# Expert stages with x laid out block-diagonally, left products over 128 partitions and three row buffers

**Profile.** The page is one execution under the profiler, slowest core; times in us unless marked ns, Lnnn a source line. Parts: engine busy times, 40 slices in busy tenths (PEclk is TensorE's granted clock), DMA queues, the critical chain, the costliest instruction groups (busy, mean ns, idle before and its releaser), DMA issues. The chain is left out here.

```text
span 2606.0 us, 93559 instructions
## 1 busy us (share of the span) xinstructions
PE 1886.8 (72%) x40582; PEld 1355.9 (52%) x40582; DVE 1682.9 (65%) x2734; ACT 981.6 (38%) x1207; POOL 788.2 (30%) x1277
## 2 busy tenths in 40 slices
PE   6976649999999889866777766345464567677773
PEld 4642225555554466655666655345464456566563
DVE  5556658888888465346666664478888556656643
ACT  2233228777777712223333332121221233333331
POOL 4125621222111331222333322264544222222211
PEclk9979869999999989867777777577787577778775
DMA  1006932222222010033333332100000244444422
GB/s 74 0 1 227 321 108 75 75 74 75 75 72 69 11 29 0 1 131 132 130 135 132 133 133 86 53 1 1 1 0 1 71 159 141 140 141 141 166 83 83
DMA packets 107611, 226.74 MB, mean 87 GB/s; under 512 B 8978, under 2 KB 76211, under 8 KB 98931
## 3 DMA queue, kind: packets, MB, share of 16 engines
q0 software_dynamic: 27648, 134.23, 14.6%
q1 hardware_dynamic: 78514, 86.30, 10.2%
q10 hardware_dynamic: 1088, 0.66, 0.1%
HBM read 179.21 MB, written 41.94 MB: 85 GB/s over the span
## 5 line engine op out<-in xcount | busy, mean ns | idle before, releaser
L829 DVE TENSOR_REDUCE mlaa_mx<-mlaa_maxp 128x1 f32<-128x512 f32 (+2 forms) x640 | 412.5, 686 | 74.0 <-PE mlaa_maxp L949 66.4
L777 ACT ACTIVATE mlaa_probs<-mlaa_expp 128x1024 f32<-128x1024 f32 x320 | 328.9, 1029 | 93.7 <-PE mlaa_expp L949 93.0
L1310 PE MATMUL moe_big<-moe_Bu,moe_xT 32*32 32x64 f32 x8192 | 144.6, 305 | 137.1 <-issue 125.8
L1919 PE MATMUL window_oT<-ident,window_weighed 128*128 128x128 f32 x768 | 105.8, 309 | 147.2 <-DVE window_weighed L2140 147.2
L1310 PEld LDWEIGHTS moe_big<-moe_Bu,moe_xT 32*32 32x32 f32 x8192 | 124.6, 142 | 154.0 <-issue 151.5
L1363 PE MATMUL moe_y<-moe_Bd,moe_Ad 64*32 64x32 f32 x8192 | 124.2, 219 | 93.2 <-issue 90.9
L1003 PE MATMUL mlaa_sump<-mlaa_probs,mlaa_v_aug 128*32 128x512 f32 (+3 forms) x2048 | 190.3, 444 | 0.0
L1919 PEld LDWEIGHTS window_oT<-ident,window_weighed 128*128 128x128 f32 x768 | 104.0, 224 | 148.9 <-DVE window_weighed L2140 76.0
L1403 PE MATMUL moe_misc<-moe_hT,router_downT 64*64 64x64 f32 x4096 | 158.7, 325 | 15.4 <-issue 12.8
L1733 ACT COPY moe_Bu<-moe_big 128x1024 f32<-128x1024 f32 x64 | 64.8, 1012 | 277.2 <-PE moe_big L1310 277.2
L1363 PEld LDWEIGHTS moe_y<-moe_Bd,moe_Ad 64*32 64x32 f32 x8192 | 111.3, 129 | 108.0 <-issue 105.6
(11 more groups left out here) (273 smaller groups left out, 4129.9 us busy)
## 6 DMA issues: line engine op xcount, KB each, us to landing
mlaa_QS<-mla_q SPq DMA_DIRECT2D x64, 256.0 KB, 2.8
mlaa_KS<-mla_k SPq DMA_DIRECT2D x64, 256.0 KB, 3.0
mla_q<-mlap_qpart SPq DMA_DIRECT2D x16, 384.0 KB, 2.6
mla_k<-mlap_kpart SPq DMA_DIRECT2D x16, 384.0 KB, 3.3
x<-in_L_attn_x SPq DMA_DIRECT2D x8, 512.0 KB, 8.5
mla_q<-mlap_qpart SPq DMA_DIRECT2D x16, 256.0 KB, 2.8
mla_q<-mlap_qspare SPq DMA_DIRECT2D x16, 256.0 KB, 2.8
mla_k<-mlap_kpart SPq DMA_DIRECT2D x16, 256.0 KB, 3.5
```

The costliest lines, as they stand in the source:

```text
L777: nc.scalar.activation(probs[s % 2][:, u, :], exp_ps[exps.buf[f"E{u}", s]][:, :], ACT.Exp)\
L829: nc.vector.tensor_reduce(out, max_ps[maxs.buf[f"M{u}", s]][:, :].rearrange("p (n k) -> p n k", n=n), AX.X, ALU.max).then_inc(max_free, 1)
L1310: mm = nc.tensor.matmul(z[to:to + 32, q % 2, n % 8, :], xT[rows, n, :], Bu[rows, k, n, :], start=True, stop=True)
L1919: mm = nc.tensor.matmul(oT_ps[t // 4][:, t % 4, :], weighed[o % 3][:, t, :], ident[:, :], start=(o == 0 and t in (t0, 4)), stop=(o == WKEY ...
```

**Old kernel.**

| | us |
|---|---|
| median of 3 runs | 2600.06 (2599.66 to 2602.24) |
| the profiled execution, own time | 2607.82 |
| the profiled execution, span | 2606.0 |
| busy over the span: PE, PEld, DVE, ACT, POOL | 1886.8, 1355.9, 1682.9, 981.6, 788.2 |
| busy from 1325 to 1390 us, 65 us inside the first expert stage: PE, PEld, DVE, ACT, POOL | 48.35, 40.91, 41.92, 21.82, 20.68 |
| busy from 2210 to 2275 us, 65 us inside the second one | 46.45, 39.36, 39.39, 21.48, 17.29 |

**Reference program.**

```python
def kmoe(x_flat, W_router, A, B, scale, bias, d_in1, d_in2, d_out1, d_out2, top_k):
    logits = x_flat @ W_router.T
    vals, idx = jax.lax.top_k(logits, top_k)
    probs = jax.nn.softmax(vals, axis=-1)
    xs = x_flat.reshape(-1, d_in1, d_in2)
    Ag = A[idx]
    Bg = B[idx]
    Y = jnp.einsum('nkoi,nij,nkpj->nkop', Ag, xs, Bg)
    out = jnp.einsum('nkop,nk->nop', Y, probs).reshape(-1, d_out1 * d_out2)
    return out * scale + bias

h = kmoe(x_flat, W_up, A_up, B_up, scale_up, bias_up, 32, 32, 64, 64, 2)
h = jax.nn.gelu(h, approximate=False)
y = kmoe(h, W_down, A_down, B_down, scale_down, bias_down, 64, 64, 32, 32, 2)
```

**Patch.** The up product on the right took x as 32x32 blocks, four quarters and two experts for each row. Now x is spread by a matmul with 0/1 rows so that each quarter of the partitions holds what it needs, transposed in two halves, and written by ScalarE, with a mask of zeros and ones, as 64x64 blocks with zeros off the diagonal; one matmul then does two blocks. The left product down ran over 64 partitions and added its two halves in PSUM; now the evicted product is laid out (as four copies of 64 partitions) so that one matmul runs over 128 partitions. The tables of indices and factors, and the small matmuls that move them, follow the new layout. The four row buffers, two for A and two for B, become three that all eight fills of a step share in turn, and the order of the gathers changes with them.

```diff
-BIG = Turns(2, [((w, u), lag) for w, lag in (("right", 0), ("left", 0), ("down", 1)) for u in range(4)] + [(("turn_x", 0), -2)])
+BIG = Turns(2, [(("right", u), 0) for u in range(4)]
+            + [(("left", 0), 0), (("left", 1), 0), (("spread_x", 0), -1), (("left", 2), 0), (("left", 3), 0), (("spread_x", 1), -1)]
+            + [(("down", u), 1) for u in range(4)] + [(("turn_x", 0), -2)])
+ROWS = Turns(3, [((w, v), lag) for w, lag in (("Au", 0), ("Bd", 1), ("Ad", 1), ("Bu", -1)) for v in range(2)])
...
-        xT = st.sb("xT", [P, 32, UI])
+        xT = st.sb("xT", [P, 2, 32, UI])
+        xsT = [st.sb(f"xsT{k}", [P, 2, 8, 2, UI]) for k in range(2)]
...
+        Zd = Bd
-        rows = {"A": [st.sb(f"rows_A{m}", [P, TAB]) for m in range(2)], "B": [st.sb(f"rows_B{m}", [P, TAB]) for m in range(2)]}
+        rows = [st.sb(f"rows{k}", [P, TAB]) for k in range(3)]
...
             def up_right(s, u):
-                    pe.wait_ge(S["xT_ready"], s + 1)
+                pe.wait_ge(S["xsT_ready"], 4 * s + u + 1)
...
                 for n in range(8 * u, 8 * u + 8):
-                    for k in range(2):
-                        for q in range(4):
-                            rows, to = slice(32 * q, 32 * q + 32), 32 * (q // 2 * 2 + k)
-                            mm = nc.tensor.matmul(z[to:to + 32, q % 2, n % 8, :], xT[rows, n, :], Bu[rows, k, n, :],
-                                                  start=True, stop=True)
+                    for m in range(2):
+                        for h in range(2):
+                            rows, to = slice(64 * h, 64 * h + 64), 64 * (h ^ m)
+                            mm = nc.tensor.matmul(z[to:to + 64, m, n % 8, :], xsT[u % 2][rows, m, n % 8, :, :].rearrange("p k i -> p (k i)"),
+                                                  Bu[rows, m, n, :], start=True, stop=True)
...
             def down_left(s, u):
                         for h in range(2):
-                            rows, g = slice(64 * h, 64 * h + 64), 2 * h + m
-                            for k in range(2):
-                                mm = nc.tensor.matmul(y_ps[32 * g:32 * g + 32, n, :], Ad[rows, m, n, k, :],
-                                                      Bd[rows, m, n, k, :], start=(k == 0), stop=(k == 1))
+                            g = 2 * h + m
+                            mm = nc.tensor.matmul(y_ps[32 * g:32 * g + 32, n, :], Ad[:, h, n, m, :], Zd[:, m, n, h ^ m, :],
+                                                  start=True, stop=True)
...
+            def spread_x(s, m):
+                big_free(("spread_x", m), s)
+                pass_waits(pe, S["pe_passed"])
+                out = big(("spread_x", m), s)
+                for b in range(2):
+                    mm = nc.tensor.matmul(out[:, b, :, :].rearrange("p n o -> p (n o)"), tab["rows_twice"][m],
+                                          xn[:, 4 * b:4 * b + 4, :].rearrange("p t d -> p (t d)"), start=True, stop=True)
+                mm.then_inc(S["spread_mm"], 1)
...
                         up_left(s, u)
-                    if nxt and u == 1:
+                    if nxt and u == 0:
                         move_up(s + 1)
+                    if nxt and u % 2 == 1:
+                        spread_x(s + 1, u // 2)
...
-            def turned(s):
+            def turned(s, m):
+                dve.wait_ge(S["spread_mm"], 2 * s + m + 1)
                 if s > 0:
-                    dve.wait_ge(S["right_mm"], 4 * s)
-                nc.vector.transpose(xT[:, :, :].rearrange("j n i -> j i n"),
-                                    xn[:, :, :].rearrange("n t (c j) -> n (t c) j", j=32)).then_inc(S["xT_ready"], 1)
+                    dve.wait_ge(S["xsT_ready"], 4 * s)
+                nc.vector.transpose(xT[:, m, :, :].rearrange("j n i -> j i n"),
+                                    big(("spread_x", m), s)[:, :, :, :].rearrange("n a b c -> n (a b c)")
+                                    .rearrange("n (i j) -> n i j", j=32)).then_inc(S["xT_ready"], 1)
...
+            def rows_free(w, v, s):
+                held = ROWS.prior[(w, v), s]
+                if held is not None:
+                    (kind, at), t = held
+                    pool.wait_ge(S[kind + "_placed"], 2 * t + at + 1)
...
             for s in range(-2, NS + 1):
-                if there(s - 2):
+                if ended:
                     add(s - 2)
-                if there(s + 1):
+                if down:
+                    fetch_Bd(s - 1, 1)
+                if nxt:
                     power(s + 1, "up")
-                for m in range(2):
-                    if there(s - 1):
-                        fetch_Ad(s - 1, m)
-                for k in range(2):
-                    if there(s + 1):
-                        fetch_Bu(s + 1, k)
-                if there(s + 2):
+                if down:
+                    fetch_Ad(s - 1, 0)
+                    fetch_Ad(s - 1, 1)
+                if nxt:
+                    fetch_Bu(s + 1, 0)
+                    fetch_Bu(s + 1, 1)
+                    fetch_Au(s + 1, 0)
+                if later:
                     bias(s + 2)
-                if there(s - 2) and more:
+                if ended and more:
                     scales(s - 2)
-                for m in range(2):
-                    if there(s + 1):
-                        fetch_Au(s + 1, m)
-                if there(s):
+                if up:
                     power(s, "down")
-                    for m in range(2):
-                        fetch_Bd(s, m)
+                if nxt:
+                    fetch_Au(s + 1, 1)
+                if up:
+                    fetch_Bd(s, 0)
...
             def read_down(s, u):
                 act.wait_ge(S["down_mm"], 4 * s + u + 1)
-                nc.scalar.copy(Bd[:, :, 8 * u:8 * u + 8, :, :].rearrange("p m n k c -> p m n (k c)"),
-                               big(("down", u), s)[:, :, :, :]).then_inc(S["zd_read"], 1)
+                src = big(("down", u), s)
+                for k in range(2):
+                    for c in range(2):
+                        ins = nc.scalar.copy(Zd[64 * k:64 * k + 64, :, 8 * u:8 * u + 8, c, :],
+                                             src[64 * c:64 * c + 64, :, :, 32 * k:32 * k + 32])
+                ins.then_inc(S["zd_read"], 1)
...
+            def place_x(s, u):
+                act.wait_ge(S["xT_ready"], 2 * s + 2)
+                if 4 * s + u >= 2:
+                    act.wait_ge(S["right_mm"], 4 * s + u - 1)
+                for k in range(2):
+                    ins = nc.scalar.activation(xsT[u % 2][:, :, :, k, :], xT[:, :, 8 * u:8 * u + 8, :], ACT.Copy,
+                                               scale=tab["halves"][:, k:k + 1])
+                ins.then_inc(S["xsT_ready"], 1)
...
                         read_right(s, u)
+                        if u < 2:
+                            place_x(s, u + 2)
...
                         scale_Au(s + 1, m)
+                        place_x(s + 1, m)
```

More of the change, by code:

```diff
@@ L1169, in _ @@
         def _(pool):
-            zero = [tab["spread"], tab["half_no"]] + [tab["rows_up"][m][k] for m in range(2) for k in range(2)]
+            zero = [tab[w] for w in ("spread", "halves", "quarters")]
+            zero += [tab[w][k] for w in ("rows_up", "rows_cross", "rows_four") for k in range(2)]
             for n in zero:
@@ L1184, in _ @@
             link = chained(dve, link_sem)
-            dve.wait_ge(zeroed, 7)
+            dve.wait_ge(zeroed, 10)
             def blocks(tile):
                 return tile.rearrange("n (h k c) -> n h k c", h=2, k=2)
-            for m in range(2):
-                for k in range(2):
[L1192 to L1195, removed]
+            each = blocks(ident[:, :])
+            both = halves_of[:, :, :, :]
+            link(nc.vector.tensor_tensor(both[:, :, 0, :], each[:, :, 0, :], each[:, :, 1, :], ALU.add))
+            link(nc.vector.tensor_tensor(both[:, 0, 1, :], both[:, 0, 0, :], both[:, 1, 0, :], ALU.add))
+            for k in range(2):
+                link(nc.vector.tensor_copy(blocks(tab["rows_up"][k])[:, :, k, :], both[:, :, 0, :]))
+                for h in range(2):
+                    link(nc.vector.tensor_copy(blocks(tab["rows_cross"][k])[:, h, k, :], both[:, 1 - h, 0, :]))
+                    link(nc.vector.tensor_copy(blocks(tab["rows_four"][k])[:, k, h, :], both[:, 0, 1, :]))
+                    link(nc.vector.tensor_copy(blocks(tab["rows_twice"][k])[:, :, h, :], each[:, :, k, :]))
+            for q in range(4):
+                link(nc.vector.memset(tab["halves"][32 * q:32 * q + 32, q % 2:q % 2 + 1], 1.0))
+                link(nc.vector.memset(tab["quarters"][32 * q:32 * q + 32, q:q + 1], 1.0))
             dve.wait_ge(loaded_r, 8 * 16)
@@ L1257, in moe @@
         picked = {w: st.sb(f"picked_{w}", [P, 2, 2]) for w in ("up", "down")}
-        index = {"up": st.sb("index_up", [P, 2], U32), "down": st.sb("index_down", [P, 3, 2], U32)}
```

(94 more changed lines are left out.)

39 lines of the change are left out of this document (10 added, 29 removed).

**After the run.** New time over old: 0.9493, so faster.

| | before | after |
|---|---|---|
| median, us | 2601.15 (2599.66 to 2602.54, 4 runs) | 2468.98 (2463.57 to 2475.86, 4 runs) |
| ratio | | 0.9493, 95% interval 0.9469 to 0.9518 |
| span of the profiled execution, us | 2606.0 | 2467.0 |
| records of TensorE (matmuls; as many weight loads) | 40,582 | 32,550 |

The kernel is faster by 132 us. In the profiles the first expert stage, from its first normalization to the first matmul of the window stage, went from 576.9 to 499.6 us, and the second, from the last window matmul to the end, from 577.5 to 511.7 us: 143.1 us together, while the rest of the program took 4.1 us more.

What follows compares the result with a forecast made beforehand. TensorE's instruction count was taken to bound the expert step: 7.9 plus 6.8 saved, less 3.9 for spreading x and 2 for waits, 8.8 us over about 15 steps, 132 us. Predicted 2,468 us, 2,410 to 2,545 us 8 times in 10.

Steps and rivals of the forecast that it cites:

- What is paid: Expert step, right product up and left product down: both paid by number of instructions, not columns; the change halves both counts.
- 14.7 us a step saved on the two products: Expert step on TensorE: halved counts save 7.9 us on the up product and 6.8 us on the left product down.
- price of 9.75 us a step: New up product, priced from the same-shaped right product down: 4,096 records, 156.0 us in all, 9.75 us a step.
- 2 us a step given back to waits: Expert step: of the net 10.8 us, 2 us returned to waits as ScalarE and VectorE gain work, leaving 8.8 us.
- can follow to about 55 us: VectorE, busy 42 of 65 us in a step with a 7.28 us wait, can follow to about 55 us a step.
- wait of 7.28 us: VectorE's wait for TensorE, placed at the end of a step, taken as room for VectorE to follow a shorter step.
- 3.9 us a step for spreading x: TensorE gains four matmuls of 512 columns, twice the columns of the 1.97 us router product: 3.9 us a step.
- The sum: Expert steps: net 10.8 us less 2 us of waits gives 8.8 us a step; about 15 full steps, 132 us.
- the three steps too many: Expert stages: the step saving of 8.8 us was counted over about 15 full steps.
- The rival: three row buffers that put the gathers on the path: Expert step: 7.9 us gather after a placement, then scaling, twice in series; some 66 us a step, 2,635 us; slower 0.09.

**Why the prediction was right.**

The kernel took 2469 us where 2468 was predicted, and its main cause held: in the expert steps TensorE paid for the number of its small matmuls. With the up product's count alone put back the kernel took 2568.3 us, and with the down product's too 2667.4 us, slower than before the change. So the smaller counts are worth 201 us of the kernel (0.0773 of 2594.75 us, put back in that order) and everything else that came with them costs 69 us. In this part, a step is cut in two: its first stretch runs from the router's logits to the first left product up, its second from there to the next logits. The terms, in the order of the sum:

- **What is paid.** Instructions and not columns: right for the left product down, at the counts before. As 8,192 records of 16 columns it cost 211.8 us, as 8,192 of 32 columns, before, 217.4 us, and as 4,096 of 32 columns, after, 93.3 us. For the up product it stopped being so with the change: with half of its records once more, each twice as wide, its busy time was 120.8 us against 121.4.
- **14.7 us a step saved on the two products.** By their rows it was 12.2 us. The left product down saved 7.8 us a step, where 6.8 was counted, but the up product only 4.4 (281.7 to 210.9 us over 16 steps), where 7.9 was counted. Its price of 9.75 us a step came from a row of the same shape, in which 28.7 us of the idle time were waits for VectorE and not instructions. It measured 13.2 us: most of its blocks took the time of the lower level of the granted clock (64 records: 1.99 us at 0.50, 1.16 us at 1.00), and 85.1 us in all are waits for x and B to be placed. Both products lie almost wholly in the first stretch, and that fell from 32.1 to 21.2 us in the mean of 12 steps, by 10.9 us. There VectorE's chain of two placements of B, two of A, one turning back and the routing became the longer one: it is busy 21.00 of 21.30 us. That it sets the stretch is shown by adding to it: with 1.9 us more of VectorE's work there the stretch took 23.2 us in place of 21.2 to 21.3, and the kernel 2512.3 us. With both counts halved a second time (every second row then gets another row's matrix) the kernel took 2462.0 us, no clear gain. That agrees, but is weaker evidence, since the up product did not get shorter by it.
- **2 us a step given back to waits.** Between the 14.7 us counted and the 10.9 us that the first stretch gave lie 3.8 us. That VectorE "can follow to about 55 us" was counted over the whole step, by its busy time; what mattered was its chain inside one stretch, which bound while VectorE still waited 4.4 to 10.6 us for the logits ahead of each stretch. The wait of 7.28 us that was put at the step's end lay inside this stretch (it ended at 1310.04, in the stretch from 1293.8 to 1327.0 us), and it is gone.
- **3.9 us a step for spreading x.** Busy it is 4.1 us (66.3 us over 16 steps), about as priced. But the second stretch grew only from 31.2 to 33.1 us, so the rest of it got 2 us shorter. The granted clock there rose from 0.919 to 0.975 of full speed; that this is the reason was not isolated. It made up for the term above.
- **The sum.** 10.9 less 1.9 is 9.0 us a step, against 8.8 predicted. There were 12 full steps and not 15, 107 us; and in the profiles the filling and draining of the two stages, which also run these products, gave another 36 us (143.1 less 107.4); the rest of the program took 4.1 us more. So the hit within 1 us is partly luck: two errors of about 2 us a step cancelled, and the three steps too many stood for the filling and draining.
- **The rival: three row buffers that put the gathers on the path (66 us a step, 2,635 us).** Part of it came true without a price. A gather of A now waits until a B has been placed, TensorE stands still 60.5 us in all behind the placing of x that waits for it, and yet the left product would have waited for VectorE: in the step shown the up product ends 20.4 us into the stretch, the second A is placed after 21.1 us. The two are close, so this path is the next limit. The gathers themselves landed in 5.9 us in place of 7.9.

**What to carry to other kernels.**

When an engine idles on "issue" in a run of tiny operations, count its records: fewer and larger ones, even with zeros in them, are faster, up to the point where the next engine's chain in that same stretch is longer. Find that point beforehand by adding up the other engine's chain between the two events that bound the stretch, not its busy share over the whole step. Once the limit has moved, the next saving of the old kind is worth nothing here, and work added to the new limit is paid: 31.4 us more of VectorE's work cost 45 us of the kernel (25 to 64 us by the two intervals). What taking work from VectorE would give was not tried. In the step shown it could be 0.7 us before the up product's end is the limit, since that comes 20.4 us into the stretch against 21.1.

**What the runs showed of the hardware.**

**Gaps at a fixed count of instructions.** The timeline of TensorE before, in the up product (the row of 1314.94 us in the earlier trace rows lies between the first two):

```profile
1311.00 2.34 PE L1310 MATMUL moe_big<-moe_Bu,moe_xT 32*32 32x64 f32 x128 [0.42 <-issue]
...
1320.54 2.06 PE L1310 MATMUL moe_big<-moe_Bu,moe_xT 32*32 32x64 f32 x128 [3.54 <-issue]
1325.33 1.74 PE L1310 MATMUL moe_big<-moe_Bu,moe_xT 32*32 32x64 f32 x102 [2.72 <-issue]
```

The gaps fall 126 to 128 matmul records apart, with as many weight loads, or a multiple of that, whatever the product. A block of 128 runs here in 2.1 to 2.3 us, but from its start to the start of the next it is 3.9 to 5.6 us. The granted clock is 0.50 in these blocks. Where a block takes about that long by itself, hardly a gap is seen (126 of the router's took 4.60 us, with none before them). The DMA queue named "instruction" moved 5.21 MB before and 4.18 MB after, 1.03 MB less for 16,064 fewer records on PE and PEld, 64 bytes each; the 318 packets before are 16 KB each in the mean, so 256 such records. The Trainium skill, in "Advanced Engine Details and Errata", section ISA Cache, gives a line of 16 KB for 256 instructions, and the spacing of the gaps agrees with it. That the gaps are the wait for the next such block is read from these counts; no run changed the supply alone.

**A tiny VectorE operation held up.** The subtraction that makes `moe_gap` (128x1) took 0.16 us in one place of the step and 2.24 us in the other, 1300.50 to 1302.74, while GpSimd's addition of y ran from 1300.36 to 1302.72. The Trainium skill, in "SBUF — State Buffer", section Who interferes with whom, says that a VectorE instruction with two SBUF inputs contends with a GpSimd instruction that reads SBUF; the two times agree. No run kept the two operations apart. The delay was there before too (2.22 us), off the path; now it is 2.1 of the 21.2 us of the stretch that VectorE sets.
